# A fused MoE, attention and FFN block on one core: attention's per-chunk norms cut into row tiles and dealt out over the steps

## The edit

- The first norm (z) and the norm of that norm (h) both come from one set of row statistics of x: with variance v, the second factor is (v(1+eps)+eps*eps)^-0.5. VectorE writes only h; ScalarE writes z, as scale and bias.
- For chunks 2 and 3 the combine of expert results moves from VectorE (four instructions) to GpSimd (two, over 512 columns), and the statistics are taken one row tile at a time.
- The second norm of chunks 0 to 2 takes its statistics tile by tile behind each tile's output; ScalarE writes its rows instead of VectorE.
- Turns and projections of chunks 2 and 3 move in mid-step (ahead of the values) and later; the splits start later, in a burst of four and a fifth apart, and the stack DMAs are placed behind them.
- Before the steps, the first turn moves one shared-expert piece earlier, and the last two pieces of chunk 1 go behind the first projections.

```diff
...
@@ -685,13 +685,18 @@
 MAX_AT, V_AT = 10.5, 14.0
 OUT_AT = (2.4, 4.4, 6.4)
-NORM2_AT = (6.5, 9.5, 12.5)
-NORM_AT = ((-3, -2, -1), (-15, -14, -10), (-14, -4, -1), (-14, -2, 0))
-TURN_AT = (0, -4, 1.0, 2.5)
-PROJ_AT = ((6, 7, 14, 15), (-1, 1.5, 9, 10), (6, 7, 14, 14), (6, 7, 14, 15))
-SPLIT_AT = ((9.2, 16.4, 0), (4.7, 12.2, 2), (9.2, 17.2, 0), (9.2, 17.2, 0))
+STAT2_AT, NORM2_AT, H2_AT, TURN2_AT = 8.5, 9, (13, 15, 17, 19), 20.5
+COMB_AT = (None, None, -13.1, -10.1)
+STAT_AT = (None, None, (-9, -9, -7, -7), (-7, -7, -3, -3))
+NORM_AT = (-3, -15, -5, -1)
+H_AT = ((-2,) * 4, (-14,) * 4, (1, 1, 3, 3), (1, 1, 3, 3))
+Z_AT = ((1,) * 4, (-8,) * 4, (5, 7, 9, 11), (5, 7, 9, 11))
+TURN_AT = (0, -4, 4, 4)
+PROJ_AT = ((6, 7, 14, 15), (-1, 1.5, 9, 10), (8, 10, 16, 18), (8, 10, 16, 18))
+SPLIT_AT = (((9.2,) * 5, (16.4,) * 5), ((4.7, 6.7, 8.7, 10.7, 12.7), (12.2, 14.2, 16.2, 18.2, 20.2)),
+            ((11.7,) * 4 + (17.1,), (19.7,) * 4 + (25.1,)), ((11.7,) * 4 + (17.1,), (19.7,) * 4 + (25.1,)))
 PRODUCTS = 6
 SPARE = (PRODUCTS, PRODUCTS + 1)
 MAX_ROWS = slice(HD * (HD - 3) + PRODUCTS, ROWS, HD)
@@ -728,23 +733,32 @@
             ev.append((done + OUT_AT[s], 3, ("out", t, s)))
         if t % CH == CH - 1 and t < NT - 1:
             c = t // CH
-            for s in range(2):
-                ev.append((done + NORM2_AT[s], 3, ("norm", c, 3 + s)))
-            ev.append((done + NORM2_AT[2], 3, ("turn2", c)))
+            ev.append((done + NORM2_AT, 3, ("norm2", c)))
+            for n in range(CH):
+                ev.append((done + H2_AT[n], 3, ("h2", CH * c + n)))
+            ev.append((done + TURN2_AT, 3, ("turn2", c)))
+        if t // CH < NCH - 1:
+            ev.append((done + STAT2_AT, 3, ("stat2", t)))
     for c in range(NCH):
         base = UNIT * SPT * CH * (c - 1)
-        for s in range(3):
-            ev.append((base + NORM_AT[c][s], 3, ("norm", c, s)))
-        ev.append((base + TURN_AT[c], 3, ("turn", c)))
+        if COMB_AT[c] is not None:
+            ev.append((base + COMB_AT[c], 3, ("comb", c)))
+            for n in range(CH):
+                ev.append((base + STAT_AT[c][n], 3, ("stat", CH * c + n)))
+        ev.append((base + NORM_AT[c], 3, ("norm", c)))
+        for n in range(CH):
+            ev.append((base + H_AT[c][n], 3, ("hrow", CH * c + n)))
+            ev.append((base + Z_AT[c][n], 3, ("zrow", CH * c + n)))
+        inside = 1.5 if c >= 2 else 3
+        ev.append((base + TURN_AT[c], inside, ("turn", c)))
         for s, at in enumerate(PROJ_AT[c]):
-            ev.append((base + at, 3, ("proj", c, s)))
+            ev.append((base + at, inside, ("proj", c, s)))
         for which in range(2):
-            at, pace = SPLIT_AT[c][which], SPLIT_AT[c][2]
-            for i in range(5):
-                ev.append((base + at + pace * i, 3, ("split", c, which, i)))
-            ready = base + at + 5 * pace + 1
+            for i, at in enumerate(SPLIT_AT[c][which]):
+                ev.append((base + at, 3, ("split", c, which, i)))
+            ready = base + SPLIT_AT[c][which][4] + 2
             free = base + LAG + 1 + UNIT * SPT * which
             ev.append((max(ready, free) if c else base + 27 - 0.1 * which, 3, ("stack", c, which)))
     ev.sort(key=lambda e: e[:2])
@@ -779,7 +793,14 @@
...
+        rstd2 = sb("rstd2", [P, NT])
+        shift2 = sb("shift2", [P, NT])
+        both_var = sb("both_variances", [P, NCH, 2, CH])
+        both_rstd = sb("both_rstds", [P, NCH, 2, CH])
+        shift = sb("shift", [P, NT])
+        minus_mean = sb("minus_mean", [P, CH])
+        minus_half = sb("minus_half", [P, 2, CH])
+        minus_one = sb("minus_one", [P, CH])
...
@@ -832,6 +855,7 @@
         job = {e: n for n, e in enumerate(e for e in timeline if e[0] in in_pM)}
         splits = {e: n for n, e in enumerate(e for e in timeline if e[0] == "split")}
+        nth_norm = {e: n + 1 for n, e in enumerate(e for e in timeline if e[0] in ("norm", "norm2"))}
         first = timeline.index(("scores", 0))
         early, main = timeline[:first], timeline[first:]
@@ -915,15 +939,31 @@
         @block.gpsimd
         def _(pool):
             ch = Chain(pool, s_p)
-            norms = [0]
-            def norm(c, s):
-                if s in (2, 4):
-                    return
-                norms[0] += 1
-                pool.wait_ge(s_var, norms[0])
-                pool.tensor_tensor(rstd[:, CH * c:CH * c + CH], mv[:, CH * c:CH * c + CH, 1],
-                                   C.c[:, Consts.HALF:Consts.HALF + CH], ALU.pow).then_inc(s_rstd, 1)
+            def shifts(to, c, scale):
+                ch.link(pool.tensor_tensor(minus_mean[:, :], mv[:, CH * c:CH * c + CH, 0], minus_one[:, :], ALU.mult))
+                ch.link(pool.tensor_tensor(to[:, CH * c:CH * c + CH], minus_mean[:, :], scale, ALU.mult))
+            def norm(c):
+                pool.wait_ge(s_var, nth_norm["norm", c])
+                ch.link(pool.tensor_tensor(both_rstd[:, c, :, :], both_var[:, c, :, :], minus_half[:, :, :], ALU.pow))
+                pool.sem_inc(s_rstd, 1)
+                shifts(shift, c, both_rstd[:, c, 0, :])
+                pool.sem_inc(s_shift, 1)
+            def norm2(c):
+                pool.wait_ge(s_var, nth_norm["norm2", c])
+                ch.link(pool.tensor_tensor(rstd2[:, CH * c:CH * c + CH], mv[:, CH * c:CH * c + CH, 1],
+                                           minus_half[:, 0, :], ALU.pow))
+                shifts(shift2, c, rstd2[:, CH * c:CH * c + CH])
+                pool.sem_inc(s_shift, 1)
+            def comb(c):
+                pool.wait_ge(C.gathered["m1"][c], 16)
+                pool.wait_ge(shared.added, c - BACK + 1)
+                rows = slice(CH * c, CH * c + CH)
+                ch.link(pool.tensor_tensor(z[:, rows, :], z[:, rows, :],
+                                           C.prob[:, rows].unsqueeze(2).to_broadcast([P, CH, D]), ALU.mult))
+                pool.tensor_tensor(x_sb[:, rows, :], x_sb[:, rows, :], z[:, rows, :], ALU.add).then_inc(s_chunk, 1)
             def do_split(c, which, i):
                 if (c, which) != (0, 1):
@@ -945,8 +985,10 @@
             for s, w in enumerate((W.wqT, W.wqrT, W.wkT, W.wkrT)):
                 pool.tensor_copy(paired[:, s, :].rearrange("p (r x) -> p r x", r=2),
                                  w[:, :].rearrange("p (x r) -> p r x", r=2)).then_inc(s_paired, 1)
+            ch.link(pool.memset(minus_half[:, :, :], -0.5))
+            ch.link(pool.memset(minus_one[:, :], -1.0))
             walk(early, {"norm": norm, "split": do_split})
-            walk(main, {"norm": norm, "split": do_split, "max_split": max_split})
+            walk(main, {"norm": norm, "norm2": norm2, "comb": comb, "split": do_split, "max_split": max_split})
         @block.scalar
         def _(act):
@@ -996,53 +1038,73 @@
                 act.activation(hT[:, 512 * c:512 * c + 512], pM[:, :], ACT.Identity,
                                scale=W.n2w[:, 0:1], bias=W.n2b[:, 0:1]).then_inc(s_free, 1)
-            for k in range(shared.steps - 1):
+            def zrow(t):
+                c, n = divmod(t, CH)
+                act.wait_ge(s_shift, nth_norm["norm", c])
+                act.activation(z[:, t, :], x_sb[:, t, :], ACT.Identity, scale=both_rstd[:, c, 0, n:n + 1],
+                               bias=shift[:, t:t + 1]).then_inc(s_z, 1)
+            def h2(t):
+                act.wait_ge(s_shift, nth_norm["norm2", t // CH])
+                act.activation(h[:, t, :], z[:, t, :], ACT.Identity, scale=rstd2[:, t:t + 1],
+                               bias=shift2[:, t:t + 1]).then_inc(s_h2, 1)
+            for k in range(HC + 1):
                 shared.act_silu(act, k)
             turn(0)
-            shared.act_silu(act, shared.steps - 1)
-            walk(early[early.index(("turn", 0)) + 1:], {"turn": turn})
+            for k in range(HC + 1, shared.steps):
+                shared.act_silu(act, k)
+            walk(early[early.index(("turn", 0)) + 1:], {"turn": turn, "zrow": zrow})
             act.wait_ge(s_va, 1)
             walk(main, {"turn": turn, "v": v, "max_turn": max_turn, "out": out, "turned": turned,
-                        "turn2": turn2, "drain": drain})
+                        "turn2": turn2, "drain": drain, "zrow": zrow, "h2": h2})
         @block.vector
         def _(dve):
             ch = Chain(dve, s_v)
-            norms = [0]
             band = C.masks32[:, HALF:HALF + SPAN]
-            def norm(c, s):
-                lo, hi = CH * c, CH * c + CH
-                if s == 0:
-                    dve.wait_ge(C.gathered["m1"][c], 16)
-                    if c >= BACK:
-                        dve.wait_ge(shared.added, c - BACK + 1)
-                    for t in range(lo, hi):
-                        dve.scalar_tensor_tensor(x_sb[:, t, :], z[:, t, :], C.prob[:, t:t + 1], x_sb[:, t, :],
-                                                 ALU.mult, ALU.add).then_inc(s_comb, 1)
-                    dve.wait_ge(s_comb, hi)
```

(93 more changed lines are left out.)

## The program it belongs to

```python
def reference(...):                      # x: [1, 2048, 128]
    x = x + 0.5 * _L0_ffn_ref(_layernorm(x), ...)          # mixture of experts and shared expert
    x = x + _L0_attn_ref(_layernorm(x), norm1_w, norm1_b, ...)   # a norm of a norm
    x = x + 0.5 * _L0_ffn_ref(_layernorm(x), ...)

def _block(x, norm1_w, norm1_b, ...):    # _L0_attn_ref; here x is already normalized
    h = _layernorm(x, norm1_w, norm1_b)
    Q, K, V = proj(wq), proj(wk), proj(wv)                 # 16 heads of 8, rotary on Q and K
    mask = jnp.where((diff >= 0) & (diff < WINDOW), 0.0, -jnp.inf)     # WINDOW = 125
    attn = softmax(Q @ K / sqrt(8) + mask)
    x = x + (attn @ V) @ wo * ls1
    h2 = _layernorm(x, norm2_w, norm2_b)
    x = x + (gelu(h2 @ w1 + b1) @ w2 + b2) * ls2
    return x
```

## Where the time went without the edit

| what | value |
|---|---|
| time, median of 3 runs | 512.32 us (511.68 to 513.82) |
| profiled execution, its own time | 512.82 us |
| span of the profile | 511.0 us |
| mean granted TensorE clock | 0.939 |
| PE busy | 429.0 us (84%) |
| DVE busy | 283.2 us (55%) |
| ACT busy | 199.5 us (39%) |
| POOL busy | 165.6 us (32%) |

### One profiled run, no edit

One profiled execution on the slowest core, in us unless ns is written; L12 is line 12 of the kernel. 1 busy time (PEld: TensorE's weight loads), 2 busy tenths in 40 slices (PEclk: granted clock), 3 DMA queues, 4 the chain that ended last, 5 costly groups with the idle time before them and its releaser, 6 DMA issues. The chain is left out here.

```text
span 511.0 us, 12556 instructions
## 1 busy us (share of the span) xinstructions
PE 429.0 (84%) x4859; PEld 316.9 (62%) x4859; DVE 283.2 (55%) x1109; ACT 199.5 (39%) x440; POOL 165.6 (32%) x222
## 2 busy tenths in 40 slices
PE   0986799998997867867988797879777898999995
PEld 0845699994563244534645465545566466999974
DVE  7452346553794777677757677225444542556534
ACT  1220254553200055533646576655213212454530
POOL 4147033333151641452154211005230470233330
PEclk9999799999998988996899899899896998999999
DMA  9995940002705032022003100000000014000023
GB/s 244 161 333 181 268 125 22 28 27 71 198 13 153 2 106 65 5 74 64 4 4 106 36 5 4 4 3 1 0 2 0 27 52 120 17 28 21 27 78 114
DMA packets 42858, 35.68 MB, mean 70 GB/s; under 512 B 4752, under 2 KB 37392, under 8 KB 42704
## 3 DMA queue, kind: packets, MB, share of 16 engines
q1 hardware_dynamic: 40080, 29.42, 22.6%
q0 software_dynamic: 2432, 5.00, 3.0%
q10 hardware_dynamic: 288, 0.47, 0.3%
HBM read 17.34 MB, written 11.05 MB: 56 GB/s over the span
## 5 line engine op out<-in xcount | busy, mean ns | idle before, releaser
L623 PE MATMUL m_bank<-m_xsT,m_expert_up 128*128 128x128 f32 x704 | 89.0, 282 | 0.0
L1086 DVE CUSTOM_DVE_ANT_0 att_shared_sg<-att_scores,masks 128x188 bf16<-128x188 f32 (+1 forms) x256 | 73.9, 345 | 22.6 <-PE att_scores L1206 19.9
L623 PEld LDWEIGHTS m_bank<-m_xsT,m_expert_up 128*128 128x128 f32 x704 | 85.5, 199 | 0.0
L992 ACT ACTIVATE att_shared_aT<-att_turned 128x512 f32<-128x512 f32 (+1 forms) x128 | 67.8, 583 | 40.0 <-PE att_turned L1241 39.7
L169 POOL DMA_INDIRECT m_results<-expert_results,row_of_slot x44 | 42.2, 959 | 84.2 <-ACT expert_results L378 81.5
L518 DVE TENSOR_TENSOR m_aT<-m_bank,m_sg 128x512 f32<-128x512 f32 x44 | 30.4, 691 | 64.1 <-ACT m_sg L389 64.1
L633 PE MATMUL m_bank<-m_expert_down,m_aT 128*128 128x128 f32 x352 | 46.7, 276 | 1.0 <-DVE m_aT L518 1.0
L1258 PE MATMUL att_out<-att_shared_aT,att_v_ones 128*16 128x128 f32 x992 | 43.1, 294 | 3.8 <-issue 1.5
L633 PEld LDWEIGHTS m_bank<-m_expert_down,m_aT 128*128 128x128 f32 x352 | 42.8, 192 | 1.4 <-DVE m_aT L518 1.4
L326 POOL DMA_INDIRECT m_sorted_rows<-h_rows,m_put_at x32 | 31.1, 972 | 37.7 <-DVE m_put_at L473 28.5
L359 ACT ACTIVATE m_xsT<-m_bank 128x128 f32<-128x128 f32 x44 | 12.2, 277 | 66.8 <-PE m_bank L612 65.6
(11 more groups left out here) (169 smaller groups left out, 728.1 us busy)
## 6 DMA issues: line engine op xcount, KB each, us to landing
att_k_stack<-att_split SPq DMA_DIRECT2D x24, 128.0 KB, 2.5
att_q_stack<-att_split SPq DMA_DIRECT2D x24, 128.0 KB, 2.4
m_sorted_rows<-m_xs SPq DMA_DIRECT2D x2, 1419.0 KB, 17.2
m_xs<-m_sorted_rows SPq DMA_DIRECT2D x4, 516.0 KB, 5.1
m_results<-zeros SPq DMA_DIRECT2D x2, 1024.0 KB, 8.8
z_rows<-m_results SPq DMA_DIRECT2D x8, 256.0 KB, 3.8
Wg<-L_ffn_Wg SPq DMA_DIRECT2D x1, 1792.0 KB, 21.2
Wu<-L_ffn_Wu SPq DMA_DIRECT2D x1, 1792.0 KB, 18.6
```

What stands on the lines that cost most here:

```text
L623: last = pe.matmul(bank_of[i % 2][:, P * c:P * c + P], wup[:, i % 2, k, P * c:P * c + P], xsT[:, i % 2, :], start=True, stop=True)
L992: act.activation(dst, src, ACT.Exp).then_inc(s_exp, 1)
L1086: dve.tensor_tensor_reduce(junk[:, n % 4, keys], pS[bank % 3][:, i, keys], table, 1.0, -3e38, ALU.add, ALU.max, mx[:, t % 4, col:col + 1]) ...
```

## Measured

The changed kernel takes 500.52 us (median of 4 runs, 499.85 to 502.23) beside 513.07 us for the kernel before (4 runs, 511.68 to 514.20). The two medians differ by 12.6 us.

What follows compares the result with a forecast made beforehand. TensorE was taken to set attention's pace until VectorE's bursts held up the row maxima, 17.8 us of waits. Sum: 512.3 - 14 - 3 + 3 + 2 = 500.3 us; predicted 500.5 us, between 493 and 509 us.

Steps and rivals of the forecast that it cites:

- this step: In attention's steps, TensorE's waits for maxima, their parts and the attention output: about 14 of 17.8 us to go.
- The clock: In attention's steps, the granted clock gives back 3 us of 5.5 us lost, since other gaps stay.
- one stretch of 20 us at 0.66: Behind the 3.40 us TensorE idle at 230.65: granted clock 0.66, four fifths busy, 5.5 us lost.
- The late stacks: At the scores of chunks 2 and 3: splits end later, stack DMAs may arrive late, 1.5 us each.
- ScalarE's new work: On ScalarE, in attention's steps: z and h2 delay exponentials by about 2 us in all.
- Before the steps: Chunk 1's rows come earlier, ending the 1.66 us gap, but the last shared-expert piece delays filler matmuls; nothing counted.

## Afterwards

### Why the time came out as predicted, and where the steps missed

The forecast was 500.5 us and the kernel takes 500.52 us, but three terms of the sum were off, and it was luck that they cancelled.

**The main cause.** The change is faster because VectorE's bursts no longer hold back the row maxima on which TensorE's next step waits. With the combine of the expert results and the second norm put back into bursts on VectorE, and all else left changed, the kernel took 508.55 us, 0.9895 of the kernel before, where the change makes it 0.9736: 8.2 of 13.5 us hang on these two. Where projections and splits stand at their old times, the same two bursts cost 13.1 us (508.71 us, 0.9879, with them and 494.92 us, 0.9624, without). Each alone costs less, 3.0 us for the combine (ratio 0.9794) and 3.7 us for the second norm (0.9808), by ratios whose intervals overlap with the changed kernel's; attention's loop was 4.1 and 4.4 us longer. In the profile TensorE's waits for the maxima, for their parts from GpSimd and for the attention output go from 17.8 to 3.2 us. The forecast had about 14 us for this step; it was 14.6.

**The rest of the gain**, about 5 us, stays when both bursts are back, when the projections and splits stand at their old times as well (0.9879), and when z is written by VectorE too (0.9898). What is left then is one set of statistics for both norms, statistics taken apart from the combine, the new places of combine, norms and transposes, and the order ahead of the steps. The last brings nothing by the profile: the first scores start 1.05 us later than before, not earlier. Which of the others it is stays open. With both bursts and the old times the profile shows two stalls fewer than before: the one of 3.40 us, behind a combine that now runs later, when GpSimd's splits are nearly over, and takes 1.20 us, and one of 2.28 us for the attention output. Its loop was 9.4 us shorter than before, more than the whole kernel gained, as that execution lost time ahead of and behind the loop.

**The clock gave back twice what was counted.** I had 3 us. With the same matmuls in attention's loop, TensorE was busy 141.68 us before and 135.12 us after, 6.6 us less in one profile of each, and the granted clock went from 0.91 to 0.95 between its levels of 1.2 and 2.4 GHz. I had priced one stretch of 20 us at 0.66 and thought other gaps would keep most of it. But the other gaps cost clock too: the granted clock was 0.83 from 280 to 290 us, around a gap of 2.68 us. At the lower clock a group of scores that took 0.36 us at 223.82 us took 0.53 us, behind the 3.40 us wait that ends at 230.65 us; behind one of 2.65 us, at 185.25 us, it still took 0.36 us. The Trainium skill (TensorE: Matmul & The Clock Gate, "HAM oscillation — how this bites in real kernels") describes idle waits after which the array runs at the lower clock again; the trace agrees in kind, with the 0.53 beside 0.36 us.

**The late stacks were priced too low.** The stacks are the DMAs that put the split parts of Q and K in place for a chunk's scores. For their delay I had 1.5 us at each of two chunk borders. They are 4.15 and 3.74 us, with 1.31 us at the border of chunk 1, which the faster loop now reaches ahead of its transfers. What the price left out is the order. The last split of K stands behind the next tile's maxima in GpSimd's order, and K's transfers stand behind the DMAs of that tile's maxima rows in SyncE's: they began 1.26 and 2.53 us after the last split was done, and with the combine taken off GpSimd 4.0 us after, so that the scores still waited 4.68 us. In that kernel GpSimd itself sat idle for 2.25 us ahead of the maxima. With projections and splits of the last two chunks at their old times, and all else changed, K's transfers began where the last split ended, and the kernel took 494.92 us, ratio 0.9624: the new places cost 5.7 us and were no part of the gain.

**ScalarE's new work cost nothing that shows.** I gave 2 us to exponentials delayed by z and the second norm's rows. With z back on VectorE, in a kernel with both bursts and the old times, the time did not fall (0.9898 beside 0.9879). The second norm's rows on ScalarE weren't tried alone, but the idle time adds up without such a cost: 14.6 us off the maxima's waits, 9.3 us on for the stacks, 6.0 us less in all.

**Before the steps** I had counted nothing, and it was nearly so. The gap of 1.66 us ahead of chunk 1's transposes is gone, but TensorE now waits 2.71 us for the last shared-expert product behind VectorE's splits.

By terms, forecast against measured in the loop, in us: waits -14 and -14.6, clock -3 and -6.6, stacks +3 and +9.3, ScalarE +2 and about 0. The forecast adds up to -12; the measured loop is 12.5 us shorter, 6.6 by the clock and 6.0 by idle time, where small waits make up the last 0.7.

**The combine was long for a reason that I had not seen.** The combine of four instructions took 1.14 us where GpSimd was idle and 3.11 us where it ran splits; back on VectorE in the changed kernel it took 2.01 us, with a split under the first half, and 3.00 us, with splits under most of it. The Trainium skill (SBUF — State Buffer, "Who interferes with whom") says that a VectorE instruction with two SBUF inputs contends with a GpSimd instruction that reads SBUF. The trace agrees: 3.11 us beside 1.14 us for the same work. This length is the smaller part of the stall, though: behind the combine of 1.14 us TensorE stood still for 2.65 us, behind that of 3.11 us for 3.40 us. On GpSimd the combine is two instructions of 1.04 and 1.28 us. The next tile's maxima stand behind it there, and TensorE waited 1.08 us for their parts, at 228.82 us.

### What to carry to other kernels

An engine that feeds the pace-setter in every step should have no other job longer than the slack of one step; moving or cutting the jobs that break this paid twice here, once for the wait and once for the clock behind it. When work is spread over a fixed order, follow the last piece to its consumer: a small piece placed behind something that waits can be later than the burst it replaced, and so can the DMA that carries it, in its own queue. And a forecast that comes out right should still be checked term by term, since here 6 us of new waits hid behind 4 us of clock and 2 us that were never spent.

### What the runs showed of the hardware

- The same VectorE combine, 128x128 f32 with two SBUF inputs, took 0.29 us each (1.14 us for four) beside an idle GpSimd and 0.78 us each on average (3.11 us for four) where GpSimd ran 128x512 instructions under most of it, which kept their 1.15 to 1.20 us.
- DMAs went out in the order in which SyncE had them: K's six, whose data was ready at 231.15 us in the kernel with the combine back on VectorE, started at 235.18 us, behind two that waited for the maxima rows.
- The clock weighed as much as the idle time: of the 12.5 us by which the loop shrank, 6.6 us are busy time of the same instructions, with the granted clock at 0.95 instead of 0.91; in the fastest kernel, 494.92 us, it was 0.98 and the same instructions took 132.78 us.
